# Row spreads over 128 rows, pick matrices by selection, separate clears and new orders on all engines, in an eight-core audio tower

## The edit

The three rows are spread with a contraction over all 128 rows, for which rows_raw is zeroed first on GpSimd and the load waits for that. The identity is 128 columns wide in place of 320. Each of the six pick matrices is made by one affine_select of 128x128 on a zeroed tile in place of four copies of 128x32. The clears of GpSimd are separate functions. The order of the calls is rewritten on the DMA queue and all four engines. On TensorE both turns of tile 0 and the spread of the projection bias come before the spread of the rows, both turns of tile 1 before the first product, and the third fold before the first projection. On VectorE bias_low comes first, and low weights 6 and 7 come earlier. On GpSimd the pick matrices come right behind the constants and the output biases behind the last division. The diff, cut to its core:

```diff
-ident_wide, ones = sb("ident_wide", [P, IDENT_W]), sb("ones", [P, P])
-ident = ident_wide[:, IDENT_AT:IDENT_AT + P]
+ident, ones = sb("ident", [P, P])[:], sb("ones", [P, P])
 ...
-rows_raw = h[0:len(ROWS), NT - 1, :]
+rows_raw = h[:, NT - 1, :]
 ...
     load_rows(0)
     load_w(0)
     load_w(1)
+    load_gates()
     load_w(2)
     load_rows(1)
+    load_b()
     load_w(3)
     load_w(4)
+    load_tables()
     load_rows(2)
-    load_gates()
-    load_tables()
-    load_b()
     load_wqkv(0)
     load_wqkv(1)
-    load_wqkv(2)
     load_unit(0)
     load_unit(1)
+    load_wqkv(2)
+    load_unit(2)
     load_wo()
-    load_unit(2)
     load_unit(3)
     load_unit(4)
     load_unit(5)
 ...
         pe.wait_ge(ident_set, 1)
 ...
-        nc.tensor.matmul(bank, ident[0:len(ROWS), r:r + 1].broadcast_to([len(ROWS), P]), rows_raw, start=True, stop=True).then_inc(rows_spread, 1)
+        nc.tensor.matmul(bank, ident[:, r:r + 1].broadcast_to([P, P]), rows_raw, start=True, stop=True).then_inc(rows_spread, 1)
 ...
     warm_up()
+    x_turn(0, 0)
+    x_turn(0, 1)
+    spread_qkv_bias()
     spread_row(0)
     spread_row(1)
-    x_turn(0, 0)
-    x_turn(0, 1)
     spread_row(2)
-    spread_qkv_bias()
-    fold_turn(0)
+    x_turn(1, 0)
+    x_turn(1, 1)
     x_product(0, 0)
-    x_turn(1, 0)
     x_product(0, 1)
     x_product(0, 2)
-    x_turn(1, 1)
     x_product(0, 3)
+    fold_turn(0)
     x_product(0, 4)
     x_product(0, 5)
     x_product(0, 6)
+    x_product(0, 7)
     x_turn(2, 0)
-    x_product(0, 7)
     x_product(1, 0)
     x_product(1, 1)
+    turn_angles()
     x_turn(2, 1)
+    y_fold(0)
+    x_product(1, 2)
     fold_turn(1)
-    x_product(1, 2)
-    y_fold(0)
     x_product(1, 3)
-    x_product(2, 0)
-    turn_angles()
     x_product(1, 4)
     x_product(1, 5)
     x_product(1, 6)
-    x_product(2, 1)
+    spread_f_bias()
     x_product(1, 7)
     y_fold(1)
+    x_product(2, 0)
+    x_product(2, 1)
     x_product(2, 2)
-    spread_f_bias()
     x_product(2, 3)
     x_product(2, 4)
     x_product(2, 5)
     h_turn(0)
+    unit_product(0)
+    unit_product(1)
+    fold_turn(2)
     x_product(2, 6)
     x_product(2, 7)
-    fold_turn(2)
+    y_fold(2)
     project(0, 0)
+    h_turn(1)
     project(0, 1)
+    project(1, 0)
+    q_turn(0)
+    unit_product(2)
+    v_slot(0)
     k_turn(0)
 ...
     def load_row_vectors():
-        act.dma_start(rows_raw, rows_in).then_inc(rows_here, 16)
+        act.wait_ge(rows_zero, 1)
+        act.dma_start(rows_raw[0:len(ROWS)], rows_in).then_inc(rows_here, 16)
 ...
-    load_row_vectors()
     load_columns()
     load_qkv_bias()
+    load_row_vectors()
     extra_high()
     bias_high()
+    w_high(0)
+    w_high(1)
+    x_high(0, 0)
+    w_high(2)
+    x_high(0, 1)
+    w_high(3)
+    bias_evacuate()
     rows_evacuate(0)
-    w_high(0)
-    x_high(0, 0)
-    w_high(1)
-    rows_evacuate(1)
-    x_high(0, 1)
-    w_high(2)
-    coef_high(0)
-    bias_evacuate()
-    w_high(3)
     w_high(4)
     w_high(5)
-    x_high(1, 0)
+    gate_tanhs()
+    rows_evacuate(1)
+    b_high()
     w_high(6)
     w_high(7)
+    coef_high(0)
+    x_high(1, 0)
     x_high(1, 1)
-    b_high()
     sums_high()
-    mask_high()
     x_high(2, 0)
+    coef_high(1)
+    x_high(2, 1)
+    angles_evacuate()
     wqkv_high(0)
-    x_high(2, 1)
 ...
     def constants():
         nc.gpsimd.memset(ones[:], 1.0).then_inc(ones_set, 1)
-        nc.gpsimd.memset(ident_wide[:], 0.0).then_inc(ident_zero, 1)
+        nc.gpsimd.memset(rows_raw, 0.0).then_inc(rows_zero, 1)
+        nc.gpsimd.memset(ident, 0.0).then_inc(ident_zero, 1)
+        pool.wait_ge(ident_zero, 1)
+        nc.gpsimd.affine_select(out=ident, in_=ident, compare_op=ALU.not_equal, fill=1.0, base=0,
+                                pattern=[[-1, P]], channel_multiplier=1).then_inc(ident_set, 1)
+        nc.gpsimd.memset(bias_columns, 0.0).then_inc(bias_zero, 1)
         nc.gpsimd.memset(minus_half[:], -0.5).then_inc(halves_set, 1)
         nc.gpsimd.memset(half[:], 0.5).then_inc(halves_set, 1)
-        pool.wait_ge(ident_zero, 1)
-        nc.gpsimd.affine_select(out=ident_wide[:], in_=ident_wide[:], compare_op=ALU.not_equal, fill=1.0, base=IDENT_AT,
-                                pattern=[[-1, IDENT_W]], channel_multiplier=1).then_inc(ident_set, 1)
-        nc.gpsimd.memset(bias_columns, 0.0).then_inc(bias_zero, 1)
-        nc.gpsimd.memset(b_stage, 0.0).then_inc(b_zero, 1)
         nc.gpsimd.memset(fold[:], 0.0).then_inc(fold_zero, 1)
         nc.gpsimd.memset(moment["x"][:], 0.0).then_inc(moment_zero, 1)
 ...
-    def clear():
+    def clear_mask():
 ...
     def pick_matrices():
-        pool.wait_ge(ident_set, 1)
+        nc.gpsimd.memset(picks[:], 0.0).then_inc(picks_zero, 1)
+        pool.wait_ge(picks_zero, 1)
         for i, (c, j) in enumerate(PICKS):
-            at = IDENT_AT + CHUNK_AT[c] - TILES[j][0]
-            for s in range(CHUNK):
-                ins = nc.gpsimd.tensor_copy(picks[:, i, quadrant(s)], ident_wide[:, at + s * SEQ:at + s * SEQ + Q])
-            ins.then_inc(picks_set, 1)
+            nc.gpsimd.affine_select(out=picks[:, i, :], in_=picks[:, i, :], compare_op=ALU.not_equal, fill=1.0,
+                                    base=TILES[j][0] - CHUNK_AT[c], pattern=[[-SEQ, CHUNK], [-1, Q]],
+                                    channel_multiplier=1).then_inc(picks_set, 1)
 ...
     constants()
+    clear_pads()
+    pick_matrices()
+    clear_b()
+    clear_mask()
+    clear_keys()
     fold_roots(0)
     w_low(1)
     w_low(3)
     w_low(5)
-    clear()
+    clear_gates()
     fold_roots(1)
-    pick_matrices()
+    gates_of_bits()
     ffn_bias()
     inverse_root("y", 0)
     inverse_root("h", 0)
-    gates_of_bits()
+    inverse_root("y", 1)
     fold_roots(2)
-    inverse_root("y", 1)
     inverse_root("h", 1)
     rope_add(0, 0)
-    add_output_bias(0)
+    inverse_root("y", 2)
     rope_add(0, 1)
-    inverse_root("y", 2)
-    add_output_bias(1)
     inverse_root("h", 2)
     rope_add(1, 0)
     rope_add(1, 1)
     rope_add(2, 0)
     rope_add(2, 1)
     divide(0)
-    add_output_bias(2)
     divide(1)
     divide(2)
     divide(3)
+    add_output_bias(0)
+    add_output_bias(1)
+    add_output_bias(2)
     inverse_root("f", 0)
     inverse_root("f", 1)
     inverse_root("f", 2)
 ...
+    bias_low()
     statistics("x", 0)
+    aggregate("x", 0)
+    fold_columns(0)
     x_scale(0, 0)
     x_scale(0, 1)
-    aggregate("x", 0)
-    bias_low()
     w_low(0)
-    fold_columns(0)
+    extra_low()
     x_low(0, 0)
+    x_low(0, 1)
+    statistics("x", 1)
     fold_place(0)
-    extra_low()
     w_low(2)
-    statistics("x", 1)
-    x_low(0, 1)
+    w_low(4)
+    aggregate("x", 1)
     x_scale(1, 0)
-    w_low(4)
-    coef_low(0)
-    aggregate("x", 1)
-    fold_columns(1)
     x_scale(1, 1)
     w_low(6)
+    w_low(7)
     x_low(1, 0)
-    w_low(7)
-    ones_for_bias()
     angle_rows()
+    coef_low(0)
+    b_low()
+    fold_columns(1)
+    x_low(1, 1)
+    sums_low()
     x_scale(2, 0)
-    x_low(1, 1)
-    b_low()
     fold_place(1)
-    sums_low()
-    x_low(2, 0)
     x_scale(2, 1)
     statistics("y", 0)
     aggregate("y", 0)
+    ones_for_bias()
+    y_centre(0)
     add_eps("y", 0)
-    y_centre(0)
+    gate_totals()
+    coef_low(1)
     y_scale(0)
-    coef_low(1)
+    x_low(2, 0)
+    x_low(2, 1)
     statistics("h", 0)
+    statistics("y", 1)
     aggregate("h", 0)
-    wqkv_low(0)
-    x_low(2, 1)
+    aggregate("y", 1)
     add_eps("h", 0)
-    statistics("y", 1)
-    aggregate("y", 1)
-    mean_shift("h", 0)
     statistics("x", 2)
     add_eps("y", 1)
+    mean_shift("h", 0)
+    y_centre(1)
     aggregate("x", 2)
+    y_scale(1)
     fold_columns(2)
+    statistics("h", 1)
+    wqkv_low(0)
+    fold_place(2)
     wqkv_low(1)
-    y_centre(1)
-    fold_place(2)
+    coef_low(2)
     h_low(0)
-    wqkv_low(2)
-    y_scale(1)
-    coef_low(2)
-    statistics("h", 1)
     aggregate("h", 1)
     add_eps("h", 1)
+    statistics("y", 2)
+    mean_shift("h", 1)
+    aggregate("y", 2)
+    wqkv_low(2)
     rope_products(0, 0)
-    mean_shift("h", 1)
+    add_eps("y", 2)
+    h_low(1)
     rope_keys(0)
-    gate_totals()
+    y_centre(2)
     rope_products(0, 1)
-    statistics("y", 2)
-    h_low(1)
-    aggregate("y", 2)
-    keys_out(0)
-    add_eps("y", 2)
-    y_centre(2)
+    wf_low(0)
     y_scale(2)
     statistics("h", 2)
     aggregate("h", 2)
     add_eps("h", 2)
+    keys_out(0)
+    mean_shift("h", 2)
     rope_products(1, 0)
-    mean_shift("h", 2)
+    rope_keys(1)
+    rope_products(1, 1)
+    h_low(2)
+    max_scores(0)
     wo_low(0)
-    rope_keys(1)
-    h_low(2)
+    shift_scores(0)
+    wo_low(1)
+    rope_products(2, 0)
     keys_out(1)
-    rope_products(1, 1)
-    max_scores(0)
-    shift_scores(0)
 ...
```

More of the change, by code:

```diff
@@ L52 @@
 PAD = 10
-IDENT_AT, IDENT_W = 96, 320
 EPS_TOK, EPS_LN = 1e-6, 1e-5
@@ L209, in audio_tower @@
```

(121 more changed lines are left out.)

## The program it belongs to

```python
tokens = x[:, :368].reshape(128, 23, 16 * 64)          # 16 frames make one token
h = layer_norm(tokens, g1, b1, 1e-6) @ W + b           # 1024 -> 512
h = layer_norm(h, g2, b2, 1e-6)
a = layernorm(h, 1e-5)
Q, K, V = rope(a @ Wq + bq), rope(a @ Wk + bk), a @ Wv + bv   # 16 heads, 4 groups of keys and values, head size 32
scores = where(causal mask, Q K^T / sqrt(32), lowest)         # 23 tokens of a sequence
h = h + softmax(scores) V @ Wo + bo
soft = sigmoid(pweight) - sigmoid(nweight)             # (512, 512, 4 bits)
weight = einsum('oin,n->oi', soft, exps * sigmoid(mask_weight)) * scale
bias = quantised(einsum('on,n->o', pbias - nbias, bexps)) * biasscale
return h + layernorm(h, 1e-5) @ weight.T + bias
```

## The kernel as it stood

| | |
|---|---|
| median of 3 runs | 102.72 us (102.3 to 103.2) |
| the profiled execution, its own time | 101.79 us |
| its span, slowest core (all cores 97.6 to 100.0) | 100.0 us |
| TensorE busy | 88.6 us (89%) |
| VectorE busy | 74.4 us (74%) |
| ScalarE busy | 52.1 us (52%) |
| GpSimd busy | 43.5 us (44%) |
| DMA, 15.58 MB | mean 156 GB/s |

### One profiled run, no edit

How to read it: one execution, slowest core, us unless ns; L and a number is a source line. 1 busy time by engine, 2 the same in 40 slices (tenths; PEclk the granted TensorE clock), 3 DMA queues, 4 the chain that set the end, 5 groups by cost and what they waited for, 6 DMA issues and landing times. The chain is left out here.

```text
span 100.0 us, 2110 instructions; the slowest of 8 cores (97.6 to 100.0 us)
## 1 busy us (share of the span) xinstructions
PE 88.6 (89%) x743; PEld 64.6 (65%) x743; DVE 74.4 (74%) x153; ACT 52.1 (52%) x86; POOL 43.5 (44%) x87
## 2 busy tenths in 40 slices
PE   6999999749999995989984799969997999999990
PEld 1334886337678883976973689736554678677880
DVE  0135799999988999999998298987995568933621
ACT  1307959145783283942635794529755934763000
POOL 7400528999971276075727022295032020179000
DMA  3959998799973000199999992000968000000152
GB/s 35 300 152 315 332 313 214 159 247 278 244 233 115 20 0 0 48 255 222 295 329 313 234 336 74 7 0 20 358 164 310 3 0 0 0 0 7 42 184 76
DMA packets 13158, 15.58 MB, mean 156 GB/s; under 512 B 1014, under 2 KB 10998, under 8 KB 13148
## 3 DMA queue, kind: packets, MB, share of 16 engines
q1 hardware_dynamic: 12854, 15.42, 52.8%
q10 hardware_dynamic: 294, 0.03, 0.3%
HBM read 14.70 MB, written 0.75 MB: 154 GB/s over the span
## 5 line engine op out<-in xcount | busy, mean ns | idle before, releaser
L350 PE MATMUL s_bank<-weights,acts 128*128 128x512 f32 (+1 forms) x24 | 10.4, 433 | 2.1 <-DVE weights L1160 2.0
L971 POOL TENSOR_TENSOR q_stage<-row_stage,with_sin 128x256 f32<-128x256 f32 (+1 forms) x6 | 6.3, 1055 | 9.4 <-DVE with_sin L1262 9.4
L352 PE MATMUL s_bank<-weights,acts 128*128 128x512 f32 (+1 forms) x24 | 9.5, 394 | 0.0
L351 PE MATMUL s_bank<-weights,acts 128*128 128x512 f32 (+1 forms) x24 | 9.4, 394 | 0.0
L350 PE MATMUL wide<-weights,acts 128*128 128x512 f32 (+2 forms) x24 | 9.0, 374 | 0.0
L352 PE MATMUL wide<-weights,acts 128*128 128x512 f32 (+2 forms) x24 | 8.6, 357 | 0.0
L351 PE MATMUL wide<-weights,acts 128*128 128x512 f32 (+2 forms) x24 | 8.6, 357 | 0.0
L351 PE MATMUL wide<-wqkv_lo,hT_hi 128*128 128x384 f32 (+1 forms) x24 | 8.1, 337 | 0.0
L352 PE MATMUL wide<-wqkv_hi,hT_lo 128*128 128x384 f32 (+1 forms) x24 | 8.1, 337 | 0.0
L350 PE MATMUL wide<-wqkv_hi,hT_hi 128*128 128x384 f32 (+1 forms) x24 | 8.1, 336 | 0.0
L350 PEld LDWEIGHTS s_bank<-weights,acts 128*128 128x128 f32 (+1 forms) x24 | 4.5, 187 | 4.3 <-issue 3.3
(11 more groups left out here) (183 smaller groups left out, 252.5 us busy)
## 6 DMA issues: line engine op xcount, KB each, us to landing
unit_stage<-in_ffn_units SPq DMA_DIRECT2D x2, 1024.0 KB, 13.1
q_stage<-in_ffn_units SPq DMA_DIRECT2D x2, 1024.0 KB, 15.0
row_stage<-in_ffn_units SPq DMA_DIRECT2D x2, 1024.0 KB, 8.6
w_stage<-in_ffn_units SPq DMA_DIRECT2D x2, 1024.0 KB, 10.3
w_stage<-in_W SPq DMA_DIRECT2D x3, 512.0 KB, 10.3
w_stage<-in_Wqkv SPq DMA_DIRECT2D x3, 512.0 KB, 5.3
row_stage<-in_x_rows SPq DMA_DIRECT2D x2, 512.0 KB, 10.7
w_stage<-in_Wo SPq DMA_DIRECT2D x4, 256.0 KB, 4.9
```

Of the source, the lines that this page charges most:

```text
L350: nc.tensor.matmul(bank, lh, rh, start=first, stop=False)
L351: nc.tensor.matmul(bank, lh, rl, start=False, stop=False)
L352: return nc.tensor.matmul(bank, ll, rh, start=False, stop=last)
L971: nc.gpsimd.tensor_tensor(q_rows[0:m, dst], with_cos[0:m, src], with_sin[0:m, src], ALU.add).then_inc(roped_q, 1)
```

## Timing with the edit

Run time went down by 3.7%.

| | before | after |
|---|---|---|
| median, us | 102.51 (102.09 to 103.2, 4 runs) | 98.99 (98.41 to 100.7, 4 runs) |
| the profiled execution, its own time | 101.79 | 98.41 |
| its span, slowest core | 100.0 | 96.6 |
| all cores | 97.6 to 100.0 | 92.8 to 96.6 |
| TensorE busy, slowest core | 88.6 | 85.7 |

The ratio is 0.9631, with a 95% interval of 0.9547 to 0.9716. They leave disturbed runs out and so are not always the quotient of the medians beside them.

What follows compares the result with a forecast made beforehand. TensorE was taken to bound the kernel (88.6 of 100.0 us busy). First product +1, waits -3, pick matrices -0.5, output biases +0.5 sum to -2 us, from 102.7 to 100.7 us, range 98.0 to 104.5.

Steps and rivals of the forecast that it cites:

- the spreads at about 3 us instead of 6.2: Row spreads on TensorE at the start: about 3 us in place of 6.2 if the pace doubles before them.
- The two waits at the start: TensorE idles about 1.5 us before the frames land and some 2 us before the bias.
- The first product's delay, counted as +1 us: First token product starts near 15 us instead of 13.45, both turns of tile 1 done: about even or 1 us late.
- I count about 3 us of these 3.9 as won: TensorE's waits for the last low weights (2.0 us) and third tile's normalised rows (1.9 us): about 3 us won.
- The pick matrices: the 0.5 us: GpSimd's 24 copies of 6.9 us become six selections and a clear, near 2.5 us: worth perhaps 0.5 us.
- The 0.5 us feared from the late output biases: Output biases behind the divisions on GpSimd may hold the last roots up for 0.5 us.
- The way to the other side: Gaps keep half pace at the start, spreads take 9 us, first product near 18, little regained: 104.8 us.

## Afterwards

### Why the gain was almost twice the forecast

The forecast was 100.7 us from 102.7, a gain of 2.0 us; the kernel took 98.99 us from 102.51, a gain of 3.5 us, inside the range. The direction was right and the size was not.

**The main cause.** The gain needs two parts together: row spreads over 128 rows, and the new orders behind the start. The spreads over 128 rows bring TensorE to its full pace before the first token product: with them put back to three rows, and all else as in the changed kernel, it took 102.64 us, a ratio of 0.9952 to before in place of 0.9631. The first product then started at 17.9 us (median of the cores) instead of 14.8. The new orders remove waits behind that: from the first product to its end TensorE idled 3.2 us instead of 6.5 (mean of the cores), and 3.1 us with three-row spreads in the new orders. With the new start alone and the later calls ordered as before, the kernel took 101.48 us, ratio 0.9851. Neither part alone gives the gain: all new orders with three-row spreads give 0.5%, and 128-row spreads in the old orders made the kernel 3.0% slower. There the load of the rows waited for a clear, and the spreads stood first on TensorE. That clear and wait alone, with three-row spreads, cost 3.1%.

**The start: right in size, without its cause.** The prediction put the first product near 15 us, if the pace doubled before the row spreads, and the spreads at about 3 us instead of 6.2. The median start was 14.8 and the spreads took 3.1 us, a mean of the cores from the start of the first to the start of the turns behind them, though on five of eight cores the pace doubled within them and not before. The same stretch took 5.7 us before; the 6.2 were three times 2.07, though the records of neighbouring spreads overlap. The two waits at the start, put at 1.5 us for the frames and 2 us for the bias, were 2.9 and 0.4 us, so their sum held and their parts did not.
**The first product's delay, counted as +1 us, was too much.** The prediction had the first product near 15 with both turns of tile 1 already done, "about even, or 1 us late", and its sum took the 1 us. The product starts 1.3 us later as a mean of the cores (1.5 by the medians), and 1.2 us of turns moved ahead of it, so it is about even (0.3 us late by the medians).

**The step that failed: "I count about 3 us of these 3.9 as won".** The 3.9 us were two waits of the slowest core. On that core they became 0 and 2.2 us, the second with another releaser, so 1.7 us was won there and not 3. Over the eight cores they were 1.5 us (low weights) and 0.7 us (the third tile's rows), and they became 0.7 us and 0.8 us. So only 0.8 us was won. Five other waits that the sum left out went instead: 1.0 us of the third query turn for GpSimd, 0.9 before the turns of the fold, 0.4 for the first tile's low halves, 0.4 for queries and 0.4 for keys; all are zero after. 0.8 us that TensorE stood idle ahead of unit products became 0.3. New ones are 0.6 us each before the first turn of the normalised rows and before the first values. The idle time fell by 3.3 us in all. So the size of the idle term was luck: it came out as the sum of other waits.

**A term that the sum did not have.** TensorE's busy time behind the first product fell by 2.3 us: the 1.2 us of turns, and 1.1 us in the products with the token, output and feed-forward weights (36.1 to 35.1). Part of that is pace too: on two cores of the kernel before, the token products came to full pace only at 15.8 and 16.7 us. No run here isolates the rest. As means of the cores, then, the start cost about nothing where the sum has +1 us, idle time fell by 3.3 us where it has 3, and the products fell by 1.1 us where it has nothing. So TensorE ends 4.3 us earlier. On the slowest core it ends 3.4 us earlier, which is about the gain of 3.5 us that the time shows.

**The pick matrices: the 0.5 us was not there.** Alone, they changed the time by a ratio of 0.9978 (0.9929 to 1.0026). GpSimd's saved time went into waiting: with that change alone it stood idle for VectorE for 1.1 to 3.0 us, by core, ahead of the first tile's root of the token layer, where before it came just in time on seven of eight cores. The 0.5 us feared from the late output biases did not show either: in the changed kernel TensorE stands idle before none of the feed-forward turns, on any core, and only its weight loads wait 0.4 us there for a normalisation. No run moves these biases alone.

**The way to the other side** that the prediction named, at 104.8 us, was a start at half pace with the first product near 18. That is what the three-row spreads gave in the new orders: 17.9 us. But the price was wrong. The prediction took it that little is regained, and the new orders won back all of it: 102.64 us, ratio 0.9952.

### What to carry to other kernels

Compare the durations of one shape at several places of TensorE's timeline before trusting a granted clock of 1.00 at the start of a kernel: 0.24 us per 128x128 record early and 0.13 later told that the start ran at half pace. Small contractions at the start may be cheaper when they are padded to all rows, but only if the clear that this needs delays nothing that stands first in line; put work whose data comes anyway (here the turns of the frames) ahead of them. Read the waits of all cores and not of the slowest one alone, and test a reordering and a faster start together as well as each alone: here only both together gave the gain.

### What the runs showed of the hardware that was not expected

- With three-row spreads in the new orders, the token products followed each other at full pace (0.23 us) only from 17.6 to 22.6 us on, by core, and on one core the full pace was lost behind the spreads. With 128 rows the last spread took 1.02 us on every core, and the products were at full pace from 13.7 to 16.0 us on.
- The time at which the pace doubles differs by core in one execution: in the changed kernel in the bias spread on three cores (the row spreads took 1.88 us there), and in the row spreads on the five others (2.33 to 3.33 us).
- The half clock comes back behind waits. The profiled executions of the eight kernels told of here hold 19 stretches at half the clock in mid-kernel, each 3.4 us long. Eighteen began during an idle wait of TensorE of 1.9 to 2.7 us or within 1.4 us of its end; not every such wait was followed by one. On the slowest core of the changed kernel the wait of 2.2 us for the value slots ended at 53.0 us, and half the clock ran from 53.8 to 57.2. In the nineteenth TensorE was busy, with three-row spreads: it is the core, told of above, that lost the full pace behind them.
